# Two-layer attention: column sums of the softmax in four 32-wide column tiles instead of two of 64

### Which function is being tuned?

```python
h = group_norm(x, gn_scale, gn_bias)              # 32 groups
qkv = einsum('oc,bcn->bon', qkv_w, h) + qkv_b     # B=8, C=512, N=1024
q, k, v = split(qkv)                              # 8 heads of 64
attn = softmax(einsum('bhcn,bhcm->bhnm', q * scale, k), axis=-1)
out = einsum('bhnm,bhcm->bhcn', attn, v)
x = x + (einsum('oc,bcn->bon', proj_w, out) + proj_b)
# layer 1: one more attention, on (2, 512, 64, 64), x = gamma * res + x
```

### What does the change do?

The matmuls of the sums become four, each with 32 columns of ones as weights and 256 queries of `acc` as moving data, written to 32 partitions and 256 columns of the same bank. Partition group q then holds the sums of the quarter q of the queries, 32 times. VectorE transposes 256 columns instead of 512. The inversion becomes eight reciprocals of 32 partitions by 8 elements: each reads the group of one quarter and writes to one of the four partition groups, so that partitions 0 to 63 get the first half of the queries and 64 to 127 the second. From there on all is as before.

```diff
-    sum_t = sb("sum_t", [P, BANK // 32, 32])
+    sum_t = sb("sum_t", [P, N // 4 // 32, 32])
     inv_t = sb("inv_t", [P, BANK // 32])
...
             r = ps[:, sum_bank(h), :]
-            nc.vector.transpose(sum_t[:].rearrange("p g c -> p (g c)"), r).then_inc(sum_turned, 1)
+            nc.vector.transpose(sum_t[:].rearrange("p g c -> p (g c)"), ps[:, sum_bank(h), 0:N // 4]).then_inc(sum_turned, 1)
             dve.wait_ge(sum_turned, b * HEADS + h + 1)
-            nc.vector.reciprocal(inv_t[:], sum_t[:, :, 0]).then_inc(inv_done, 1)
+            for part in range(4):
+                for q in (part // 2 * 2, part // 2 * 2 + 1):
+                    last = nc.vector.reciprocal(inv_t[part * 32:(part + 1) * 32, q % 2 * 8:q % 2 * 8 + 8],
+                                                sum_t[q * 32:(q + 1) * 32, :, 0])
+            last.then_inc(inv_done, 1)
...
-            for c in range(2):
-                last = nc.tensor.matmul(ps[c * HD:(c + 1) * HD, sum_bank(h), :], ones[:],
-                                        acc[:, h % 2, c * BANK:(c + 1) * BANK], start=True, stop=True)
+
+            for q in range(4):
+                last = nc.tensor.matmul(ps[q * 32:(q + 1) * 32, sum_bank(h), 0:N // 4], ones[:, 0:32],
+                                        acc[:, h % 2, q * N // 4:(q + 1) * N // 4], start=True, stop=True)
             last.then_inc(sum_ready, 1)
```

### What did one profiled run look like?

One profiled execution on the slowest core, in us unless ns is written; L12 is line 12 of the kernel. 1 busy time (PEld: TensorE's weight loads), 2 busy tenths in 40 slices (PEclk: granted clock), 3 DMA queues, 4 the chain that ended last, 5 costly groups with the idle time before them and its releaser, 6 DMA issues.

```text
span 2623.8 us, 39301 instructions
## 1 busy us (share of the span) xinstructions
PE 2577.9 (98%) x13824; PEld 1816.1 (69%) x13824; DVE 1688.2 (64%) x2659; ACT 969.7 (37%) x1222; POOL 1072.1 (41%) x453
## 2 busy tenths in 40 slices
PE   6999999999999999999999999999999999999998
PEld 5666765776586567557666765776578888888887
DVE  5687478658746874775687478557565565556555
ACT  2353145235414432451353145235442343234322
POOL 0497079329805950991496079329800000000000
PEclk9999999999999999999999999999999999999999
DMA  3662554266346525543662554264442222222222
GB/s 132 189 153 77 168 147 112 89 198 144 82 147 174 130 93 178 128 97 113 189 153 77 172 147 110 87 201 109 109 144 91 83 73 80 88 86 70 80 88 80
DMA packets 149240, 319.43 MB, mean 122 GB/s; under 512 B 22992, under 2 KB 23632, under 8 KB 149072
## 3 DMA queue, kind: packets, MB, share of 16 engines
q1 hardware_dynamic: 146512, 317.09, 42.2%
q10 hardware_dynamic: 2560, 0.26, 0.1%
HBM read 176.50 MB, written 100.66 MB: 106 GB/s over the span
## 4 chain that ended last, share of the span: by engine, by line
issue 67%; PE 24%; POOL 5%; DMA 2%; DVE 1%; POOLq 1%; SPq 0%; ACT 0%; DVEq 0%; ACTq 0%
PE ps L1170 13%; POOL acc L318 5%; PE ps L1121 4%; PE ps L1130 2%; PE ps L1142 2%; DMA l_k_ll<-l_k_ll 2%; PE ps L1112 1%; POOLq L315 0%; SPq L910 0%; PE ps L1151 0%; DMA x_sb<-x_scratch 0%; DVE l_k_ll L1069 0%; DVE pt L558 0%; ACT l_q_st L973 0%; DMA x_scratch<-pt 0%
## 5 line engine op out<-in xcount | busy, mean ns | idle before, releaser
L318 POOL TENSOR_TENSOR acc<-acc,pt 128x1024 f32<-128x1024 f32 x384 | 913.9, 2380 | 30.1
L513 DVE TENSOR_REDUCE half_max<-ps 128x1 f32<-128x512 f32 x1024 | 662.7, 686 | 220.1 <-PE ps L669 218.6
L347 ACT ACTIVATE pt<-ps 128x1024 f32<-128x1024 f32 x512 | 514.9, 1026 | 142.6 <-PE ps L678 140.4
L318 POOL TENSOR_TENSOR acc<-pt 128x1024 f32<-128x1024 f32 x64 | 153.6, 2399 | 779.3 <-ACT pt L347 779.1
L726 PE MATMUL ps<-pt,v_sb 128*64 128x512 f32 x2048 | 451.1, 593 | 0.0
L669 PE MATMUL ps<-k_hi_rows,q_hi_rows 64*128 64x512 f32 x1024 | 438.0, 459 | 2.9 <-DVE half_max L513 2.3
L678 PE MATMUL ps<-q_hi_rows,k_hi_rows 64*128 64x512 f32 x1024 | 346.2, 406 | 0.0
L726 PEld LDWEIGHTS ps<-pt,v_sb 128*64 128x64 f32 x2048 | 145.7, 137 | 288.1 <-issue 269.6
L651 PE MATMUL ps<-ho,wqkv_hi 128*128 128x512 f32 x1024 | 323.3, 397 | 0.0
L678 PE MATMUL ps<-q_sh,one_row 64*128 64x512 f32 x1024 | 313.9, 392 | 0.0
L678 PE MATMUL ps<-q_lo_rows,k_hi_rows 64*128 64x512 f32 x1024 | 294.0, 391 | 0.0
(11 more groups left out here) (111 smaller groups left out, 3782.2 us busy)
## 6 DMA issues: line engine op xcount, KB each, us to landing
k_hi_rows<-k_hi_scratch SPq DMA_DIRECT2D x128, 256.0 KB, 4.8
k_lo_rows<-k_lo_scratch SPq DMA_DIRECT2D x128, 256.0 KB, 4.4
ho<-o_stage SPq DMA_DIRECT2D x128, 256.0 KB, 3.7
x_sb<-x_scratch SPq DMA_DIRECT2D x36, 512.0 KB, 4.9
x_res<-x_scratch SPq DMA_DIRECT2D x66, 256.0 KB, 2.8
xb<-x SPq DMA_DIRECT2D x32, 512.0 KB, 5.7
q_hi_scratch<-pt SPq DMA_DIRECT2D x64, 256.0 KB, 2.6
q_lo_scratch<-pt SPq DMA_DIRECT2D x64, 256.0 KB, 2.9
```

What stands on the lines that cost most here:

```text
L318: nc.gpsimd.tensor_tensor(sums, pt[:, 0, :] if j == 1 else sums, pt[:, j, :], ALU.add).then_inc(acc_done, 1)
L347: nc.scalar.activation(pt[:, t, :], ps[:, bank:bank + 2, :].rearrange("p a n -> p (a n)"), ACT.Exp).then_inc(exp_done, 1)
L513: nc.vector.tensor_reduce(half_max[:, c * QT // 2 + t, half:half + 1], ps[:, j % 2, :], AX_X, ALU.max, negate=True).then_inc(max_done, 1)
```

### What were the times without the change?

| | before |
|---|---|
| median of 3 runs | 2628.78 us (2627.5 to 2631.01) |
| profiled execution | 2625.59 us, span 2623.8 us |
| TensorE matmul busy | 2577.9 us (98%) |
| TensorE weight loads busy | 1816.1 us (69%) |
| VectorE busy | 1688.2 us (64%) |
| ScalarE busy | 969.7 us (37%) |
| GpSimd busy | 1072.1 us (41%), all in the first layer |
| granted TensorE clock | 1.00 of full speed |

### Did it help?

New time over old: 0.9937, so faster.

| | before | after |
|---|---|---|
| median | 2628.14 us (2623.85 to 2631.01, 4 runs) | 2611.43 us (2610.48 to 2611.67, 4 runs) |
| ratio | | 0.9937, 95% interval 0.992 to 0.9954 |
| span of the profiled execution | 2623.8 us | 2609.4 us |
| TensorE matmul busy | 2577.9 us | 2556.9 us |
| VectorE busy | 1688.2 us | 1764.7 us |

The kernel is 16.7 us (0.63%) faster; the interval allows 12 to 21 us. VectorE works 77 us more and it hardly shows.

The account below looks back on a forecast made before the run. TensorE was taken to bound the attention part; 5 x 0.33 + 0.43 = 2.1 us saved per batch, times 8 batches about 16.6 us, gave 2612.5 us, range 2604 to 2630.

Parts of the forecast that it names:

- Four narrow tiles run together, so streaming halves from 0.86 to 0.43 us: TensorE's sums of a head: four tiles of 32 stream together, so streaming falls from about 0.86 to 0.43 us.
- The two other ways it could have gone: Narrow tiles run only two at a time, or wait for eight successive weight loads: about 2634 us; slower had chance 0.14.
- The values after the sums use tiles of another width, which costs 0.10 us: TensorE, sums to 64-wide values: an added shape change costs 0.10 us, leaving 0.33 us net for most heads.
- Only six of eight heads count, as heads 5 and 6 save time in a stretch that GpSimd bounds: End of a batch: savings of heads 5 and 6 are lost in the last sums' wait for GpSimd, already 0.33 us.
- GpSimd's gap in the other heads leaves room: GpSimd's additions: its gap of 0.89 us per head leaves room for TensorE's saving.
- VectorE stays hidden: VectorE: eight reciprocals of 1.0 to 1.6 us replace one of 0.25, hidden in 2.70 us idle before the next maxima.
- The sum: Whole kernel: heads 0 to 4 and 7 save 2.1 us per batch, about 16.6 us over 8 batches.

### Why was the prediction right?

The main cause of the gain: four 32-wide column tiles stream 256 columns each at the same time, where two 64-wide tiles streamed 512 each. The stage of TensorE, which bounds this part of the kernel, falls from 0.91 to 0.56 us per head. With matmuls just as short but in two tiles of 64, the stage stayed at 0.91 us and the kernel took 2626.6 us, against 2627.14 us for the kernel before, timed again together with it.

Step by step:

- **Four narrow tiles run together, so streaming halves from 0.86 to 0.43 us: right.** Issuing the four matmuls twice took the stage from 0.56 to 1.00 us, so one pass is 0.44 us. In the trace four records start within 0.05 us of each other; with two tiles of 64 and the same 256 columns it is two. The two other ways it could have gone are out with this: the tiles don't run only two at a time, and their eight weight loads don't hold the stage one after another, as all eight are over within 0.16 us. The Trainium skill describes tiles that hold separate weights and run at once (TensorE: Matmul & The Clock Gate, Part 3: Packing small matmuls — row/col tiling), with 2.38 times the speed for three 32-wide column tiles; this case's runs agree on the concurrency and have twice the speed from two tiles to four.
- **The values after the sums use tiles of another width, which costs 0.10 us: nearly right, and it is the term that was a little small.** In a mid-batch head the stage fell by 0.35 us, but the values grew from 7.04 to 7.09 us, and their first weights are no longer loaded under the sums: the load moved from 0.43 us ahead of its matmul to the moment in which that starts. Of the 0.43 us of halved streaming 0.30 are left, so the change of shape costs 0.13 us, and the head gains 0.30 us where 0.33 was forecast (by GpSimd's first additions 18.01 us to 17.72 us on average). The Trainium skill says that changing the tiling mode, not just the tile, drains TensorE (TensorEngine Tiling (Array Packing), Key Properties); the late load in the trace agrees.
- **Only six of eight heads count, as heads 5 and 6 save time in a stretch that GpSimd bounds: right.** GpSimd adds without a gap from the first addition of head 6 to the end of head 7, and the last sums of the batch wait for it, so what TensorE saves inside that stretch only makes it wait longer: 1.01 us instead of 0.33. With the change in heads 5 and 6 alone the kernel kept its time within the noise (2625.56 us against 2627.14, ratio 0.9995, 0.9986 to 1.0004) and the wait became 1.00 us; a gain of about 0.1 us per batch shows in the trace. Without this step the sum would have been 8 batches x (7 x 0.33 + 0.43) = 22 us, 5 us too much.
- **GpSimd's gap in the other heads leaves room: right.** It fell from 0.89 to 0.56 us. By estimate no more than these 0.56 us can still be had per head from TensorE alone, as GpSimd would then add without a gap in every head.
- **VectorE stays hidden: right, with less room than thought.** Eight reciprocals take 1.65 us, just over the 1.0 to 1.6 us forecast. VectorE still waits 1.28 us for the next scores, 2.70 before. With VectorE's old work put back (its divisors then don't fit the new layout, so this kernel is good for its time only) it took 2609.11 us against 2611.43. Their ratios to the kernel before, 0.9931 (0.9915 to 0.9948) and 0.9937 (0.992 to 0.9954), overlap, and seven batches in the traces differ by 0.5 us.
- **The sum: right on the total, partly by luck.** Forecast were 2.1 us per batch and 16.6 us in all, which taken from 2628.78 us is 2612.2 us; the forecast said 2612.5. In the traces a batch lasts 236.03 us before ((1755.73 - 103.49) / 7, between GpSimd's first additions) and 234.09 us after ((1742.23 - 103.57) / 7): 1.94 us, times 8 is 15.5 us. The five stretches into which the sums of heads 0 to 4 fall gain 0.29 us each where 0.33 was forecast, and the rest of a batch gains about 0.5 us where 0.43 was. The timed medians differ by 16.7 us, the profiled spans by 14.4 us (2623.8 and 2609.4). The spans hold the second layer too, which the change doesn't touch; there TensorE's waits for the DMA of `l_k_ll` alone come to 7.0 us before and 8.2 us after. So that 16.6 us forecast met 16.7 us measured is partly luck; the mechanism is good to about 1 us in 16.

### What carries over to other kernels?

Where a matmul's output needs only few rows (sums with ones as weights), split the moving columns over more, narrower column tiles, and count the change of tile shape that this brings, 0.13 us per head here. It is worth it where the streaming that is saved, 0.43 us here, is clearly more. Count a saving on the bounding engine only up to the next point where it waits for another engine's unbroken chain, and look for that wait in the profile even where it is short (0.33 us here). More, smaller instructions on an engine that idles cost next to nothing as long as its idle time holds them: compare their sum (1.65 us in place of 0.25) with the idle time that the timeline shows ahead of its next work (2.70 us).

### What did the runs show of the hardware?

In the kernel after the change reciprocals of 32 partitions by 8 elements take 0.195 us each and start about 0.21 us apart (eight in 1.65 us), although no semaphore stands between them; one of 128 by 16, with eight times the elements, takes 0.25 us. Two copies of 128 partitions, also without a wait between them, overlap in the same kernel:

```profile
244.83 0.18 DVE L493 COPY stt<-gs 128x32 f32<-128x32 f32 x1
244.92 0.17 DVE L494 COPY stt<-gs 128x32 f32<-128x32 f32 x1
```

They start 0.09 us apart though each is 0.17 to 0.18 us long. The Trainium skill states, as a model, a rule that would do this (VectorE: DVE Perf Modes, Two Vector instructions with no wait between them): an instruction whose input or output starts in another group of 32 partitions than the last one's is held until all earlier ones are done. Here every reciprocal behind the first reads another group than the one ahead of it. The spacing agrees, but no run tried another order, so it isn't shown that the groups are the cause.
